# Attention and butterfly FFN in one kernel: the row maxima of the first 18 query tiles are taken from pairs of score pieces, with the differences accumulated by TensorE

### What is the reference?

```python
xn = _layernorm(x, axis=-1)                       # x: (2, 4096, 256)
qkv = (xn @ W_qkv + b_qkv).reshape(B, D, 3, 16, 16).transpose(2, 0, 3, 1, 4)
q, k, v = (qkv[0], qkv[1], qkv[2])
scores = jax.nn.softmax(jnp.einsum('bhip,bhjp->bhij', q, k), axis=-1)
attn = jnp.einsum('bhij,bhjp->bhip', scores, v)   # 2 x 16 heads of 4096 x 4096 scores
...
return x + attn + ffn(xn)                         # butterfly FFN, not touched here
```

### What does the change do?

For the first 18 tiles (PAIRED = QT + 2) the eight pieces form four pairs. For each pair TensorE multiplies the tile with the first piece's keys and accumulates on it the product with the second piece's negated keys, in one bank ("apart"); ScalarE rectifies that into `probs[:, 3]`; TensorE multiplies with the second piece's keys in another bank ("second"); VectorE adds the two and takes the maximum. The negated keys are made once by ScalarE (`minus_k`, two activations of 48 x 1,024 elements, behind the loads of k and the stores of stage 1), in the memory of the second key buffer. In these tiles the ring has seven banks. From tile 18 on the old way is used. The preset of `maxima` with LOWEST fills the columns that the pairs do not write.

```diff
--- before.py
+++ after.py
@@ -73,6 +73,8 @@
     TURN_TILE = 2
     AHEAD = QT + 5
     COLUMNS = PIECES - 1
+    PAIRS_OF_TILE = PIECES // 2
+    PAIRED = QT + TURN_TILE
     WEIGHT_OPS = 36
     LOWEST = -3.4e38
 
@@ -445,16 +447,26 @@
         LAST_OF_HALF = [max(r for r in range(2 * QG) if SCORE[r][0] == h) for h in range(2)]
 
 
-        use_of, by_vector, by_scalar = {}, [], []
+        use_of, by_vector, by_scalar, bank_of, use_before, last_in = {}, [], [], [], [], {}
 
         def use(what, vector):
-            use_of[what] = len(by_vector)
+            n = len(by_vector)
+            use_of[what] = n
             by_vector.append(int(vector))
             by_scalar.append(int(not vector))
-
-        use((0, DIFFERENCE), False)
-        for n in range(TILES_ALL + TURN_TILE + 1):
-            if n % QT == TURN_TILE and n > QT:
+            bank_of.append(n % 7 if n < 2 * PAIRS_OF_TILE * PAIRED else 4 + n % 3)
+            use_before.append(last_in.get(bank_of[n]))
+            last_in[bank_of[n]] = n
+
+        PAIR = [(1, 0), (0, 0), (1, 1), (0, 1)]
+        for n in range(PAIRED):
+            for i in range(0, PAIRS_OF_TILE, 2):
+                for what in ("apart", "second"):
+                    for pair in (i, i + 1):
+                        use((n, what, pair), what == "second")
+        use((PAIRED, DIFFERENCE), False)
+        for n in range(PAIRED, TILES_ALL + TURN_TILE + 1):
+            if n % QT == TURN_TILE:
                 use(("neg", n // QT - 1), True)
             for j in range(PIECES if n < TILES_ALL else 0):
                 if j != DIFFERENCE:
@@ -464,8 +476,14 @@
         vector_uses, scalar_uses = list(accumulate(by_vector)), list(accumulate(by_scalar))
 
         def region(n):
-            return ps_max[:, n % 3, :]
-
+            return psum[:, bank_of[n], :]
+
+        def spilled(n):
+
+            return PAIRS_OF_TILE * PAIRED + n - PAIRED + 1
+
+        s_minus = sem("minus_k_made")
+        s_lowest = sem("maxima_preset")
         s_ones = sem("k_ones_made")
         s_ones_in = sem("k_ones_in_place")
         s_vc = [sem(f"v_cols_loaded{n}") for n in range(2)]
@@ -628,13 +646,34 @@
                     nc.scalar.activation(probs[:, 2 * (u % 2) + half, BANK * g:BANK * g + BANK],
                                          ps_s[:, r % 4, :], ACT.Exp).then_inc(s_exp, 1)
 
+                def minus_k():
+                    wait_for_stores(act)
+                    act.wait_ge(s_k[0], 16 * K_LOADS)
+                    for lower in (0, HALF_P):
+                        src, dst = (k[lower:lower + ROWS, :].rearrange("p (c two k) -> p c two k", two=2, k=BANK)[:, :, 1, :]
+                                    for k in k_rows)
+                        nc.scalar.activation(dst, src, ACT.Copy, scale=-1.0).then_inc(s_minus, 1)
+
+                def rectify_pair(n, i):
+                    nth = PAIRS_OF_TILE * n + i
+                    act.wait_ge(s_diff_ps, nth + 1)
+                    if nth >= QG:
+                        act.wait_ge(s_region_free, vector_uses[use_of[(nth - QG) // PAIRS_OF_TILE, "second",
+                                                                      (nth - QG) % PAIRS_OF_TILE]])
+                    nc.scalar.activation(probs[:, 3, BANK * (nth % QG):BANK * (nth % QG) + BANK],
+                                         region(use_of[n, "apart", i]), ACT.Relu).then_inc(s_spilled, 1)
+
                 def rectify(n):
-                    act.wait_ge(s_diff_ps, n + 1)
-                    if n >= 2:
+                    act.wait_ge(s_diff_ps, spilled(n))
+                    if n >= PAIRED + 2:
                         act.wait_ge(s_region_free, vector_uses[use_of[n - 2, MERGED]])
                     nc.scalar.activation(spill[:, n % 2, :], region(use_of[n, DIFFERENCE]), ACT.Relu).then_inc(s_spilled, 1)
 
-                for n in range(AHEAD):
+                minus_k()
+                for n in range(PAIRED):
+                    for i in range(PAIRS_OF_TILE):
+                        rectify_pair(n, i)
+                for n in range(PAIRED, AHEAD):
                     rectify(n)
                 act.wait_ge(s_ones_in, 16 * 4)
                 for r in range(QG):
@@ -660,7 +699,7 @@
                     column = COLUMNS * (n % QT) + j - (j > DIFFERENCE)
                     largest = maxima[:, n // QT % 2, column:column + 1]
                     if j == MERGED:
-                        dve.wait_ge(s_spilled, n + 1)
+                        dve.wait_ge(s_spilled, spilled(n))
                         dve.wait_ge(s_region, vector_uses[use])
                         nc.vector.tensor_tensor_reduce(merged[:, :], region(use), spill[:, n % 2, :], 1.0, LOWEST,
                                                        ALU.add, ALU.max, accum_out=largest).then_inc(s_region_free, 1)
@@ -668,8 +707,19 @@
                         dve.wait_ge(s_region, vector_uses[use])
                         nc.vector.tensor_reduce(largest, region(use), axis=AX_X, op=ALU.max).then_inc(s_region_free, 1)
 
+                def reduce_pair(n, i):
+                    use, nth = use_of[n, "second", i], PAIRS_OF_TILE * n + i
+                    column = COLUMNS * (n % QT) + i
+                    dve.wait_ge(s_spilled, nth + 1)
+                    dve.wait_ge(s_region, vector_uses[use])
+                    largest_of_pair = probs[:, 2, BANK * (nth % QG):BANK * (nth % QG) + BANK // 2].bitcast(BF16)
+                    nc.vector.tensor_tensor_reduce(largest_of_pair, region(use), probs[:, 3, BANK * (nth % QG):BANK * (nth % QG) + BANK],
+                                                   1.0, LOWEST, ALU.add, ALU.max,
+                                                   accum_out=maxima[:, n // QT % 2, column:column + 1]).then_inc(s_region_free, 1)
+
                 def negate(m):
-                    dve.wait_ge(s_region_free, vector_uses[use_of[QT * m + QT - 1, PIECES - 1]])
+                    dve.wait_ge(s_region_free, vector_uses[use_of[(QT - 1, "second", PAIRS_OF_TILE - 1) if m == 0 else
+                                                                  (QT * m + QT - 1, PIECES - 1)]])
                     nc.vector.tensor_reduce(neg_max[:, :], maxima[:, m % 2, :].rearrange("p (t r) -> p t r", t=QT),
                                             axis=AX_X, op=ALU.max, negate=True).then_inc(s_fin, 1)
 
@@ -700,13 +750,18 @@
                     dve.wait_ge(s_o_free, s + 1)
                     nc.vector.reciprocal(recip[:, :], o_t[:, :, HD]).then_inc(s_recip, 1)
 
+                nc.vector.memset(maxima[:, :, :], LOWEST).then_inc(s_lowest, 1)
+                dve.wait_ge(s_lowest, 1)
                 for n in range(TILES_ALL + AHEAD + 1):
                     m, t = divmod(n, QT)
                     s, u = divmod(n - AHEAD, QT)
                     if m > 0 and t == TURN_TILE and m <= SUPER:
                         copy_rows(m - 1)
                     for j in range(PIECES):
-                        if n < TILES_ALL and j != DIFFERENCE:
+                        if n < PAIRED:
+                            if j % 2 == 0:
+                                reduce_pair(n, j // 2)
+                        elif n < TILES_ALL and j != DIFFERENCE:
                             reduce_piece(n, j)
                         if 0 < m <= SUPER and t == 1:
                             if j == 1:
@@ -724,10 +779,30 @@
             def _(pe):
                 def free_region(use):
 
-                    if use >= 3 and by_vector[use - 3]:
-                        pe.wait_ge(s_region_free, vector_uses[use - 3])
-                    if use >= 3 and by_scalar[use - 3]:
-                        pe.wait_ge(s_spilled, scalar_uses[use - 3])
+                    before = use_before[use]
+                    if before is not None and by_vector[before]:
+                        pe.wait_ge(s_region_free, vector_uses[before])
+                    if before is not None and by_scalar[before]:
+                        pe.wait_ge(s_spilled, scalar_uses[before])
+
+                def pairs(n, i):
+
+                    m, t = divmod(n, QT)
+                    if t == 0 and i == 0:
+                        pe.wait_ge(s_q[m], 16 * LOADS)
+                    for what, keys, second in (("apart", k_rows[0], 0), ("apart", k_rows[1], 1), ("second", k_rows[0], 1)):
+                        for pair in (i, i + 1):
+                            half, two = PAIR[pair]
+                            lower, at = HALF_P * half, BANK * (2 * two + second)
+                            if keys is not k_rows[1]:
+                                free_region(use_of[n, what, pair])
+                            last = nc.tensor.matmul(region(use_of[n, what, pair]), q_rows[m][lower:lower + ROWS, P * t:P * t + P],
+                                                    keys[lower:lower + ROWS, at:at + BANK],
+                                                    start=keys is not k_rows[1], stop=what == "second" or keys is k_rows[1])
```

(15 more changed lines are left out.)

### What did one profiled run look like?

The page is one execution under the profiler, slowest core; times in us unless marked ns, Lnnn a source line. Parts: engine busy times, 40 slices in busy tenths (PEclk is TensorE's granted clock), DMA queues, the critical chain, the costliest instruction groups (busy, mean ns, idle before and its releaser), DMA issues. The chain is left out here.

```text
span 5697.2 us, 97022 instructions
## 1 busy us (share of the span) xinstructions
PE 5638.7 (99%) x35808; PEld 2621.3 (46%) x35808; DVE 4916.6 (86%) x9103; ACT 4947.0 (87%) x9595; POOL 524.5 (9%) x482
## 2 busy tenths in 40 slices
PE   8899999999999999999999999999999999999999
PEld 5444444444444444444444444444444444444698
DVE  6699999999999999999999999999999999996233
ACT  3279999999999999999999999999999999999544
POOL 2225664000000000000000000000000000000000
PEclk9789999999999999999999999999999999999999
DMA  8611121000000000000000000000000000000111
GB/s 288 198 35 41 47 65 43 21 16 13 19 21 21 21 20 16 20 21 21 18 14 16 20 21 21 21 16 19 21 21 20 15 13 21 21 21 2 34 44 40
DMA packets 232759, 196.99 MB, mean 35 GB/s; under 512 B 171752, under 2 KB 192616, under 8 KB 220520
## 3 DMA queue, kind: packets, MB, share of 16 engines
q1 hardware_dynamic: 228848, 168.00, 10.3%
q0 software_dynamic: 3456, 23.07, 1.4%
HBM read 128.07 MB, written 60.82 MB: 33 GB/s over the span
## 5 line engine op out<-in xcount | busy, mean ns | idle before, releaser
L628 ACT ACTIVATE probs<-psum 128x512 f32<-128x512 f32 x8192 | 4222.7, 606 | 292.4 <-PE psum L768 290.2
L669 DVE TENSOR_REDUCE maxima<-psum 128x1 f32<-128x512 f32 x6144 | 4032.6, 685 | 365.3 <-PE psum L746 258.5
L746 PE MATMUL psum<-k_rows,q_rows 48*128 48x512 f32 x7168 | 2570.1, 460 | 2.0 <-ACT spill L635 0.9
L782 PE MATMUL psum<-probs,v_cols 128*32 128x512 f32 x16384 | 2182.5, 605 | 0.0
L768 PE MATMUL psum<-q_rows,k_rows 50*128 50x512 f32 x8192 | 2061.1, 424 | 0.0
L746 PEld LDWEIGHTS psum<-k_rows,q_rows 48*128 48x128 f32 x7168 | 1208.8, 185 | 1288.9 <-DVE maxima L665 812.5
L768 PEld LDWEIGHTS psum<-q_rows,k_rows 50*128 50x128 f32 x8192 | 1265.1, 185 | 133.9 <-ACT probs L628 44.5
L665 DVE CUSTOM_DVE_ANT_0 merged<-psum,spill 128x512 bf16<-128x512 f32 x1024 | 696.5, 680 | 4.0 <-issue 3.1
L635 ACT ACTIVATE spill<-psum 128x512 f32<-128x512 f32 x1024 | 612.3, 598 | 94.7 <-PE psum L746 93.2
L782 PEld LDWEIGHTS psum<-probs,v_cols 128*32 128x32 f32 x16384 | 322.5, 108 | 619.5 <-issue 321.8
L746 PEld LDWEIGHTS psum<-k_diff,q_rows 48*128 48x128 f32 x1024 | 189.3, 185 | 850.5 <-DVE maxima L669 793.6
(11 more groups left out here) (87 smaller groups left out, 1904.9 us busy)
## 6 DMA issues: line engine op xcount, KB each, us to landing
q_rows<-q_parts SPq DMA_DIRECT2D x128, 256.0 KB
q_parts<-parts SPq DMA_DIRECT2D x32, 512.0 KB, 6.1
k_parts<-parts SPq DMA_DIRECT2D x32, 512.0 KB, 3.6
k_rows<-k_parts SPq DMA_DIRECT2D x64, 256.0 KB
q_rows<-q_parts SPq DMA_DIRECT2D x128, 128.0 KB
planes<-in_up_planes POOLq DMA_DIRECT2D x10, 1024.0 KB, 10.9
planes<-in_down_planes POOLq DMA_DIRECT2D x10, 1024.0 KB, 7.0
y<-in_x SPq DMA_DIRECT2D x16, 512.0 KB, 5.8
```

The source lines that it names most:

```text
L628: nc.scalar.activation(probs[:, 2 * (u % 2) + half, BANK * g:BANK * g + BANK], ps_s[:, r % 4, :], ACT.Exp).then_inc(s_exp, 1)
L669: nc.vector.tensor_reduce(largest, region(use), axis=AX_X, op=ALU.max).then_inc(s_region_free, 1)
L746: nc.tensor.matmul(region(use_of[n, j]), q_rows[m % 4][lower:lower + ROWS, P * t:P * t + P], keys[lower:lower + ROWS, :], start=True, stop ...
L782: last = nc.tensor.matmul(ps_o[VW * g:VW * g + VW, :], v_cols[:, KT * (head % 2) + UNITS * half + at, :], probs[:, 2 * (u % 2) + half, BAN ...
```

### What were the times without the change?

| | us |
|---|---|
| median of 3 runs | 5698.63 (5697.08 to 5701.19) |
| the profiled execution, its own time | 5699.03 |
| its span in the profile | 5697.2 |
| PE busy | 5638.7 (99%) |
| PE weight loads (PEld) busy | 2621.3 (46%) |
| DVE (VectorE) busy | 4916.6 (86%) |
| ACT (ScalarE) busy | 4947.0 (87%) |
| POOL (GpSimd) busy | 524.5 (9%) |

### What was expected?

VectorE was taken to bound the stretch of maxima alone: start 237.5, plus 1.5, 18 x 3.2 = 57.6 and 9.2, ends at 305.8 against 322.3 us, 16.5 less, so 5682 us, range 5672 to 5699.

### What happened to the run time?

The edit hardly moved the run time (-0.46%).

The changed kernel takes 5670.56 us (5668.88 to 5674.86, 6 runs) against 5697.73 us before (5696.19 to 5701.19, 6 runs): 27.2 us less, a ratio of 0.9954 with a 95% interval of 0.9944 to 0.9964. The profiled execution took 5674.86 us and is the slowest of the six.

A forecast was written before the change was run, and what follows sets the result against it.

The forecast's parts named there:

- What bounds the stretch, and that its gain reaches the end: Stretch of maxima alone, 230.5 to 322.3 us: VectorE sets the pace, and the main loop behind only starts earlier or later.
- The price of a tile: Each of the 18 paired tiles: four VectorE merges at 2.8 to 3.0 us, taken as 3.2 on average, against 4.58 before.
- slow beginning of TensorE: Early paired tiles, TensorE near half clock: the excess of 3.2 us a tile on average over VectorE's 3.0.
- TensorE's twelve matmuls as a brake: Paired tiles: twelve matmuls cost up to 4.6 us near half clock; slower case some 5.1 a tile, about 5716 us, chance of slower 0.09.
- The rise of its clock: Stretch of maxima alone: twelve matmuls a tile keep TensorE truly full, so its clock rises from 0.50 towards 1.00.
- The late start: Before the first tile: negated keys wait for stage 1's last store, then about 2 x 1.2 us; TensorE starts at 237.5, not 230.5.
- The ring: Start of the paired tiles: 1.5 us to fill the ring was counted, but no gain from more banks.
- The tail: Two tiles taken the old way between the paired ones and the first scores: 4.58 us each, 9.2 together.

### Why was the prediction wrong?

The kernel became faster by 27.2 us where 16.5 were forecast. The main cause of the gain is that VectorE, whose passes of 0.61 us set the pace of the first 18 tiles, has four of them a tile instead of seven; the wider ring of PSUM banks adds a smaller part. With three passes a tile put back and all else of the change kept, the kernel took 5703.45 us, 32.9 us more than the changed one and 5.5 us more than the one before (5697.93 beside it).

- **What bounds the stretch, and that its gain reaches the end: right in the main.** The prediction named VectorE and said that the loop behind only starts earlier. The first scores came at 293.48 us instead of 322.28, 28.8 us earlier, and 27.2 us of it are in the medians.
- **The price of a tile: mis-sized, and this is the step that failed.** The prediction took four merges "at 0.68 us each and some hand-over" as 2.8 to 3.0 us, and 3.2 with a slow beginning of TensorE. The 18 tiles took 47.1 us, 2.62 each, of which 2.45 are four merges (VectorE's passes that add and take the maximum). That is 10.5 us of the 12.3 by which the stretch ended earlier than predicted (305.8 against 293.48): the merges were priced at 18 x 3.0 = 54 us and took 44, TensorE's slow beginning at 3.6, while its half clock cost 0.4, and VectorE's work on the finished maxima (negating, splitting and copying them) at tile 17, which was not in the sum, took 2.7. There is no hand-over to add: a recorded length of 0.69 us is longer than the pace, since the next pass starts before the last one has ended. The trace of the kernel before showed it already, in seven passes that with a wait of 0.29 filled 4.58 us: (4.58 - 0.29) / 7 = 0.61, and in two passes of 0.68 that filled 1.29. The Trainium skill, in "Vector Engine (DVE) Microarchitecture Reference", section "Measured stream behaviour on trn2", gives 1.0417 ns a column and about 75 ns an instruction after overlap, measured on integer streams; for 512 columns that comes to an estimate of 608 ns. The trace agrees: 0.61 us.
- **TensorE's twelve matmuls as a brake: far too high. The rise of its clock: right for most of the stretch, but worth little.** The prediction took 1.53 us for four matmuls of scores as what four cost at half clock, and so up to 4.6 us a tile. From 240 to 245.9 us, at a granted clock of 0.50, the matmuls start 0.214 us apart, so twelve take 2.57 us, just above VectorE's 2.45. The 1.53 us were those of a lone group from its first start to its last end, and a single record in it is 0.62 to 0.79 long. The Trainium skill, in "TensorE: Matmul & The Clock Gate", section "Packing small matmuls", says that matmuls with their weights in different row groups run concurrently; the pairs alternate between rows from 0 and rows from 64, and a matmul's record of 0.62 us beside a start every 0.214 agrees with it. The clock did rise, to 0.90 on average from 246 to 281 us; had it stayed at 0.50, the stretch would by these figures have been some 18 x 0.12 = 2 us longer, an estimate. The gain does not come from it: when the matmuls with the negated keys were left out, the eight that remain ran at 0.50, and the kernel took 5669.77 us.
- **The late start: right.** The wait for the last store and the negation put TensorE's first matmul at 236.7 us, where 237.5 was predicted, and cost 7.5 us at VectorE's first pass. The two activations took 2.13 us together, predicted as 2.4; the ring filled in 2.0 us, predicted as 1.5.
- **The ring: not in the sum.** The three banks of before let VectorE wait 17 times, 4.8 us in all. Seven banks with the old seven passes gave 5.1 us by the medians, 5692.88 against 5697.93, with an interval that just includes no change; in the trace the first scores came 6.5 us earlier. They are also the condition for the rest: the changed kernel with three banks took 5713.65 us, about 4.9 us a tile.
- **The tail: mis-sized by 1.5 us.** The two tiles between the paired ones and the first scores, which are taken the old way, were counted at 4.58 each, 9.2 us; from VectorE's first pass of tile 18 to the first scores it was 7.7, since TensorE's matmuls of scores do not wait for the last passes of tile 19.

The parts of the 36.4 us by which the 18 tiles became shorter add up: 54 passes fewer at 0.61 are 32.9, the waits of the ring 4.8, and the work on the finished maxima at tile 17, which spreads the passes apart by 2.7 us instead of 1.4, takes back 1.3. The runs divide them nearly so: seven banks alone shortened the 18 tiles by 6.7 us, which leaves 29.7 for the passes, and three passes a tile put back lengthened them by 30.1. The late start takes 7.5 us from the 36.4.

### What carries over to other kernels?

Take the price of a pass from the distance between the starts of passes that follow each other without idle time, not from its recorded length plus a hand-over: 0.61 us instead of the 0.75 that 3.0 us for four allows is 10 us over 72 passes, and the range was missed by 1.4. A busy share of 100% does not settle which engine sets the pace either; the distance between the starts and the waits of the other engine do. When one engine paces a stretch, matmuls and activations added beside it are free as long as their own pace at the clock that is granted, not their latency, fits (here 2.57 us against 2.45 at the half clock, so nearly); but each intermediate result holds a bank while two engines pass it on, so the ring must grow with it, and the same change is a loss with three banks (5713.65 us) and a gain with seven (5670.56).

### What did the runs show of the hardware that was not expected?

TensorE's busy share did not follow its work or its clock: windows that show PE as busy for 35.00 of 35.00 us had 116 matmuls at a granted clock of 0.50 (the 1.2 GHz level) in one kernel and 176 at 0.90 in the other, at the same pace of VectorE. The recorded busy share of TensorE therefore says neither how much it works nor which clock it has.

Two small operations of VectorE on the finished maxima at tile 17 took longer while GpSimd (POOL) worked. First the kernel after, then the one with three passes more a tile, where GpSimd paused:

```profile
282.00 1.29 POOL L571 TENSOR_TENSOR fold<-w_up,planes 128x512 f32<-128x512 f32 x1
...
282.07 1.26 DVE L728 CAST neg_parts<-neg_max 128x16 bf16<-128x16 f32 x1
```

```profile
313.98 0.17 DVE L731 CAST neg_parts<-neg_max 128x16 bf16<-128x16 f32 x1
```

The second (TENSOR_TENSOR, 128x16) took 0.82 us and 0.17, and in the kernel without the negated keys' matmuls the two took 0.33 and 0.72, in the kernel before 0.91 and 0.16. Each of these that took over 0.3 us ends 0.03 to 0.04 us after an operation of GpSimd. So a microsecond or two at tile 17 hangs on how the two engines happen to meet; this is read from the traces, and no run was made to test it.

The return to the full clock behind the stretch is not always equally fast. In the profiled execution of the changed kernel TensorE was still at 0.50 from 308 to 313 us, 15 to 20 us after the first scores, while in the kernel before it was at 1.00 from 337 us, 15 us after them (windows of the kernel after, then of the one before):

```profile
308.00:313.00 5.00, 5.00 (x21) 1.77 (x19) 2.33 (x4) 2.06 (x4) 3.85 (x3) 0.50 0.13 52
```

```profile
337.00:342.00 5.00, 5.00 (x36) 2.08 (x33) 4.71 (x9) 4.62 (x9) 0.00 (x0) 1.00 0.13 52
```

From the first scores to VectorE's first transpose of sums (384.35 us after, 410.21 before) that execution took 90.9 us, the one before 87.9, so some 3 us of the 28.8 were given back there. This fits its being the slowest of the six. The traces of the other kernels agree. With the clock back 12.5 to 14.5 us after the first scores (the kernel before, seven banks alone, three passes more, no negated keys' matmuls), that way took 87.6 to 88.4 us; with 16.9 (three banks in the changed kernel) 89.5; with 20.6 (the changed kernel) 90.9. What delays the clock was not tried and stays open, and so do the 1.7 us that this execution lost further on.
